# Extra TensorE matmuls in the preparation of five attention phases

## The edit

A function `keep_busy(n)` issues n matmuls of the bf16 identity (128x128) with the 512 columns of the causal mask table into `bank[2]`, which is the first half of `double[0]`. Nothing reads their result, and they wait for nothing and signal nothing; the next real use of the bank starts it anew. In each attention phase 16 stand ahead of `prepare(p, 0)`, 6 behind it, and 6 behind `prepare(p, 1)`; in A3 6 more stand behind `turn_pairs(0)`. These are 146 matmuls in all. No other instruction is changed.

```diff
+            def keep_busy(matmuls):
+                for _ in range(matmuls):
+                    mm(bank[2], identb, g("c_causal"), start=True, stop=True)
+
             def attention(p):
                 if p == A2:
                     pe.wait_ge(bt_in, 16)
+                keep_busy(16)
                 prepare(p, 0)
+                keep_busy(6)
                 if p == A3:
                     turn_pairs(0)
+                    keep_busy(6)
                 maxima(p, 0, range(16))
                 prepare(p, 1)
+                keep_busy(6)
                 turn_maxima(p, 0)
                 if p == A3:
                     turn_pairs(1)
```

## What the kernel has to compute

```python
x = x + tanh(g_xattn[0]) * L0_xattn(layernorm(x), ctx, mask)
x = x + tanh(g_ffn[0])   * L0_ffn(layernorm(x))      # mixture of 8 experts
...                                                  # L1, L2, L3 likewise
def xattn(q_in, kv):                                 # 16 heads of 8 features
    q, k, v = q_in @ WQ, kv @ WK, kv @ WV
    s = where(mask, scale * q @ k.T, -1e9)           # per head, 256 x 256
    return softmax(s) @ v @ WO
```

## The kernel as it stood

| | |
|---|---|
| time, median of 3 runs (lowest to highest) | 2412.15 us (2411.99 to 2420.2) |
| the profiled execution: its own time, its span | 2425.41 us, 2423.2 us |
| TensorE busy | 2035.7 us (84%) |
| VectorE, ScalarE, GpSimd busy | 54%, 40%, 18% |
| mean granted TensorE clock of the span | 0.893 |
| chain that ended last | PE 59%, DVE 18%, issue 10%, ACT 9% |
| start of the first transpose of A0, A1, A2, A3, A4 | 41.91, 333.14, 650.34, 859.93, 1130.35 us |
| TensorE idle just before it | 0.91, 9.92, 9.52, none, 35.68 us |

### Its profile

How to read it: one execution, slowest core, us unless ns; L and a number is a source line. 1 busy time by engine, 2 the same in 40 slices (tenths; PEclk the granted TensorE clock), 3 DMA queues, 4 the chain that set the end, 5 groups by cost and what they waited for, 6 DMA issues and landing times.

```text
span 2423.2 us, 60729 instructions
## 1 busy us (share of the span) xinstructions
PE 2035.7 (84%) x25646; PEld 1223.2 (50%) x25646; DVE 1303.5 (54%) x3229; ACT 967.8 (40%) x1580; POOL 430.2 (18%) x134
## 2 busy tenths in 40 slices
PE   4977968599799968653986999899999999999996
PEld 1335744355334434441333666666666666666665
DVE  6553146433433354513446766766766766766673
ACT  0332424211122212220333556555655656655653
POOL 0000000000000000022004433333332342342340
PEclk9898977799889966865898999999999999999998
DMA  7001100000000010021010000000000000000000
GB/s 232 1 1 35 35 0 1 19 27 27 1 1 1 1 35 1 1 79 26 14 46 1 2 29 21 3 29 11 13 28 11 13 28 11 13 28 11 12 2 11
DMA packets 45061, 52.23 MB, mean 22 GB/s; under 512 B 5248, under 2 KB 38992, under 8 KB 43776
## 3 DMA queue, kind: packets, MB, share of 16 engines
q1 hardware_dynamic: 43776, 46.32, 6.3%
q0 software_dynamic: 1024, 2.10, 0.3%
HBM read 44.67 MB, written 3.74 MB: 20 GB/s over the span
## 4 chain that ended last, share of the span: by engine, by line
PE 59%; DVE 18%; issue 10%; ACT 9%; DMA 1%; POOL 1%; SPq 1%; DVEq 0%; POOLq 0%; ACTq 0%
PE mixed L820 5%; PE double L1656 4%; PE single L1446 4%; ACT arena L1153 4%; PE double L710 4%; PE single L678 3%; PE double L1487 3%; PE mixed L846 3%; PE double L727 3%; PE single L1442 3%; PE mixed L1514 3%; PE double L1484 2%; DVE arena L962 2%; PE double L1482 2%; PE double L761 2%
## 5 line engine op out<-in xcount | busy, mean ns | idle before, releaser
L1235 POOL TENSOR_TENSOR arena<-arena 128x2048 f32<-128x2048 f32 x48 | 218.0, 4542 | 614.0 <-DVE arena L958 614.0
L1871 DVE TENSOR_REDUCE mx<-single 128x2 f32<-128x512 f32 (+1 forms) x320 | 208.1, 663 | 192.8 <-PE single L1446 190.2
L2153 ACT ACTIVATE arena<-double 128x1024 f32<-128x1024 f32 (+1 forms) x160 | 148.5, 982 | 314.3 <-PE double L1495 314.3
L678 PE MATMUL single<-arena 128*128 128x512 f32 x384 | 211.2, 633 | 3.6 <-DVE arena L958 2.7
L1248 POOL DMA_INDIRECT slots_in<-arena x16 | 15.5, 972 | 1041.5 <-DVEq L2018 1036.9
L1153 ACT ACTIVATE arena<-double 32x1024 f32<-32x1024 f32 x192 | 194.6, 1014 | 4.6 <-PE double L772 0.8
L957 DVE TENSOR_TENSOR arena<-single,arena 128x512 f32<-128x512 f32 x192 | 132.0, 688 | 102.2 <-ACT arena L1123 99.2
L1239 POOL TENSOR_TENSOR arena<-arena 128x2048 f32<-128x2048 f32 x48 | 172.8, 3622 | 76.6 <-DVEq L969 76.6
L1446 PE MATMUL single<-arena 32*128 32x256 bf16 (+1 forms) x640 | 144.3, 315 | 11.5 <-DVEq L1864 6.2
L820 PE MATMUL mixed<-arena 128*128 128x128 f32 x768 | 113.2, 312 | 39.1 <-DVE arena L995 39.1
L820 PEld LDWEIGHTS mixed<-arena 128*128 128x128 f32 x768 | 106.4, 217 | 60.9 <-issue 57.9
(11 more groups left out here) (289 smaller groups left out, 3591.3 us busy)
## 6 DMA issues: line engine op xcount, KB each, us to landing
arena<-in_w SPq DMA_DIRECT2D x32, 256.0 KB, 3.2
arena<-relb_line SPq DMA_DIRECT2D x2, 3072.0 KB, 21.2
arena<-in_l_wqkv SPq DMA_DIRECT2D x6, 1024.0 KB, 5.0
arena<-in_l_wqkv SPq DMA_DIRECT2D x6, 512.0 KB, 3.5
arena<-in_l_wo SPq DMA_DIRECT2D x6, 512.0 KB, 3.8
arena<-in_w SPq DMA_DIRECT2D x16, 176.0 KB
arena<-in_l_w SPq DMA_DIRECT2D x6, 384.0 KB, 2.9
arena<-in_cb SPq DMA_DIRECT2D x1, 2016.0 KB
```

Of the source, the lines that this page charges most:

```text
L678: mm(bank[k % 2], xsT[:, j * P:j * P + P], wqk[:, 512 * c:512 * c + 512], start=True, stop=True).then_inc(pj_psum, 1)
L1235: gp.tensor_tensor(t1[:, j, :], t1[:, j, :], t2[:, j, :], ALU.add).then_inc(pool_step, 1)
L1871: v.tensor_reduce(mx[:, qt, 2 * hp:2 * hp + 2], bank[i % 2].rearrange("p (h k) -> p h k", h=2)[:, :, seen_keys(p, qt)], AX.X, ALU.max).the ...
```

## Expected

Each phase prepares alone, with TensorE waiting on other engines or busy at the 1.2 GHz clock. About 13 us added less 11 us returned gave +2 us: 2414 us, range 2398 to 2425 us.

## Timing with the edit

Change in run time: -0.49%.

| | before | after |
|---|---|---|
| median of 7 runs each (lowest to highest) | 2411.99 us (2398.18 to 2420.2) | 2399.08 us (2391.73 to 2411.22) |
| profiled execution: own time, span | 2425.41, 2423.2 us | 2411.22, 2409.0 us |
| TensorE busy, mean granted clock | 2035.7 us, 0.893 | 2044.6 us, 0.909 |

The ratio after to before is 0.9951, 95% interval 0.9928 to 0.9973: faster by about 12 us, where no change (+2 us) was forecast. The time lies inside the forecast range, near its lower end. Both profiled executions took some 12 to 13 us more than the median of their kernel, so the two traces are compared with each other.

What follows compares the result with a forecast made beforehand.

Steps and rivals of the forecast that it cites:

- A clock raised ahead of the steps falls again after a few of them: Maxima steps behind the first projection: the raised clock falls after a few steps, giving back 2 us in each of four phases.
- The clock lasting through the steps: Other side: raised clock lasts through all sixteen steps; third phase 10 us, others 16 us saved; faster by over 0.5%: 0.21.
- The six behind each second projection: Ahead of the turn of the maxima, which follows without a wait: 1.3 to 2.4 us per phase, some 8 us added.
- The sixteen ahead of the fourth phase: The fourth phase starts with no idle time: 5 us charged, less 2 us for a faster projection.
- six ahead of its pair turn: Six more matmuls ahead of the fourth phase's pair turn: 1.5 us added.
- The sixteen ahead of the first phase: The first phase starts after 0.91 us of idle time: 1 us charged.
- The second phase gains 3 us behind its preparation: The second phase, slow well after its preparation, gains 3 us from the raised clock.

## Afterwards

### Why the prediction was wrong

The kernel became faster by 0.49% (interval 0.27% to 0.72%), about 12 us; 2 us slower had been forecast. **The main cause is the third attention phase: its sixteen maxima steps ran at the 2.4 GHz clock, 14.12 us instead of 23.98 us.** These two durations came back in every trace: 14.12 us in six kernels with added matmuls behind that phase's first projection, 23.98 us in four without. With the added matmuls in that phase alone the kernel took 0.9923 of the time before, and with six matmuls in the whole kernel, behind that phase's first projection, 0.9953. **The second cause is not the work of the matmuls but their number**: 146 matmuls of 8 columns in idle time, which do nothing else than move the code behind them, gave 0.9966 (0.9939 to 0.9993), about 8 us. With the third phase's matmuls and 118 of those without work, as many instructions again, the kernel took 0.9924. So, in us of 2412: number of instructions -8; third phase -10 (0.9924 / 0.9966); the other four phases +6.5 (0.9951 / 0.9924), together some -12. That the sum fits follows from how its terms are made and is no check. The -10 is borne out by the steps (9.9 us) and the -8 by the layer stack (8.7 us); the intervals behind the +6.5 overlap (0.9898 to 0.9951 and 0.9928 to 0.9973), so that a cost of the other phases is likely and not shown. With matmuls in all phases but the third the kernel took 1.0036, but the layer stack of that kernel took 12 us more than before, so that this ratio does not tell their cost. Of the 15 us between the forecast (2414 us) and the result (2399 us), the third phase's steps make 8 us, as 9.9 us came back instead of 2 us, and the number of instructions another 8 us.

Point by point:

- *A clock raised ahead of the steps falls again after a few of them: the step that failed.* The fall had been inferred from a stretch in which TensorE was busy for the whole time at the low clock without raising it, and was put at 2 us back in each of four phases. It held in the first and the fifth phase: matmuls went back to 0.61 us after six and after eight steps, with 1.7 and 2.4 us back. It did not in the third, whose steps kept TensorE busy for 13.00 of 13.00 us at the high clock: the clock stayed at 1.00 through all of them, and 9.9 us came back instead of 2. A busy stretch that does not raise the clock can still keep it. What tells the phases apart stays open: the fifth phase's steps leave TensorE waiting (busy 5.31 of 6.00 us when its clock was about to fall), but elsewhere in the trace before it was busy for 16.31 of 20.00 us at 1.00. The Trainium skill (TensorE: Matmul & The Clock Gate, What's actually happening) says that the default state is throttled and that activity releases it; in the trace before, 23.68 of 24.00 us busy by the profile did not release it, and here the measurement decides how far that sentence carries.
- *The clock lasting through the steps was named as the other side, at 10 us in the third phase and 16 us in the others, and given too little weight.* Its first half came true (9.9 us). Its second half did not come: the others gave 1.7, 0.6, 0.0 and 2.4 us. The second phase's steps, 11.80 us before, stand close to what VectorE needs for sixteen maxima of 0.69 us, and in the fourth phase TensorE stood idle for 4.53 us ahead of the steps, whose matmuls then took 0.39 and 0.61 us as before.
- *A term was missing: the place of the code behind the change.* TensorE waits at fixed instructions of the layer stack's loop with nothing in the profile to release it. With 116 matmuls of 8 columns added, two instructions each, the pair of transposes at the head of the loop's body was held twice at each jump back (17.9 us in all instead of 6.7 us), and the kernel took 1.2% more; with 146 it took 0.34% less. By the Trainium skill (Runtime: NRT & Kernel Launch, Instruction fetch mechanics) instructions come in 16 KiB blocks, and a taken branch whose target is not held makes the engine wait for a fetch. The trace before agrees: one instruction queue moved 133 packets and 2.18 MB from 1350 to 2250 us, 16.4 KB each, and the head of the loop waits once for each jump back. That page's remark that crossing a block is mostly hidden agrees by number, 32 such waits for 133 packets, but those that are left were worth up to 1.2% of the kernel when they moved. That the waits are fetches is read from this and not shown; what was shown is that the number of instructions alone moves them. The 0.34% is mostly not the waits themselves (40.5 us instead of 41.6 us in the stack) but TensorE's busy time there, 1022.3 us instead of 1029.8 us for the same matmuls, with the clock low for 64 us instead of 79 us; why the number of instructions brings that is open.
- *The six behind each second projection cost 8 us: right kind, a little low.* The traces show 10.6 us in five phases. They were the dearest part of the change: without them, and with 30 matmuls of 8 columns to keep the number of instructions, the kernel took 0.9899 (0.9863 to 0.9935) instead of 0.9951.
- *The sixteen ahead of the fourth phase cost 5 us less 2, and six ahead of its pair turn 1.5 us: too high.* They cost nothing. From the third phase's last numerator transpose to the fourth phase's first scores the traces took 17.40 us before and 16.89 us after, and the half microsecond is not theirs either: it was 16.92 us with the added matmuls in the third phase alone, and 17.32 us with them everywhere but in the third phase. The first scores wait for VectorE's work on queries and keys, with TensorE idle for 8.08 us ahead of them before and 4.53 us after; what was added went into that wait.
- *The sixteen ahead of the first phase cost 1 us: rather low.* The first scores came 4.0 us later in the trace after. But they differ from run to run: over all ten traces they came at 50.5 to 53.8 us with added matmuls in this phase (mean 52.6) and at 49.7 to 51.3 us without (mean 50.7), about 2 us apart. In the second, third and fifth phase the sixteen did fit: 6.48, 6.02 and 32.15 us of idle time were left.
- *The second phase gains 3 us behind its preparation: it gained nothing* (from its turn of the maxima to its last numerator transpose 94.3 us before and 98.6 us after; in the other eight traces 94.4 to 96.3 us, with matmuls in this phase or without).

### What to carry to other kernels

Price a raised clock by the stretch behind it, with both cases as bounds: the clock lasts through it, or falls after a few steps. Here six matmuls in a wait that was there anyhow bought the whole stretch in one phase (9.9 us) and six to eight of sixteen steps in two others; a low clock in a busy stretch did not tell which. Put them only into waits: behind the second projection, where the next engine wants the turned maxima at once, they cost about their full length (10.6 us for 30). Before a gain or a loss under 1% is put down to what an added instruction does, add as many that do nothing: in this kernel they alone moved the time from -0.34% to +1.2%.

### What was not expected of the hardware

- With TensorE busy for 23.68 of 24.00 us the granted clock stayed at 0.50 (the third phase before); when six more matmuls ahead had raised it, it stayed at 1.00 through the same instructions, 13 us and more. The same work ran steadily at either level.
- 116 matmuls of 8 columns in an idle stretch cost 1.2%, 146 gain 0.34%. The waits that they move stand more than 100 us behind them. The 116 made a second wait of up to 2.9 us between the first two transposes of a loop at each jump back, after which matmuls ran at the low clock's durations (0.64 us instead of 0.39 us).
